# Weighted sums of a graph layer: one matmul per edge tile, seven row places, and the out-degrees summed in the same stage

### What is the reference?

```python
# layer 0: weighted sums by destination
att_exp = jnp.exp(att_raw - att_max[dst])
att_sum = jax.ops.segment_sum(att_exp, dst, num_segments=N)
att_w = att_exp / (att_sum[dst] + 1e-08)
contrib = (att_w * larvae)[:, None] * h_src
pressure = jax.ops.segment_sum(contrib, dst, num_segments=N)
...
# layer 2: six GCN blocks of this kind
deg = jax.ops.segment_sum(jnp.ones_like(dst, dtype=jnp.float32), dst, num_segments=n)
dis = jnp.where(deg > 0, jax.lax.rsqrt(jnp.maximum(deg, 1.0)), 0.0)
msg = xw[src] * (dis[src] * dis[dst])[:, None]
out = jax.ops.segment_sum(msg, dst, num_segments=n)
```

### Which lines change?

The rows of a tile are laid out as 67 adjacent columns (33 high, 33 low, a one), so that one matmul serves an eighth of a tile; they have seven places, and the visit ranges are loaded into registers every 14 tiles instead of every two. Two windows of the counts are loaded with each tile into seven places and summed by identity matmuls into the out-degrees there; the sums in the first GCN go away. Layer 2's own load of the counts is issued by ScalarE in the linear stage, after the linear's weights have landed.

```diff
+WL = 7
+RW = 2 * (D + 1) + 1
-def weighted_sums(nc, g, raw, G, me, sums):
+def weighted_sums(nc, g, counts, raw, G, me, sums):
...
-        rows = t.sb("rows", [P, SL, JP, 3, D + 1], F16)
+        rows = t.sb("rows", [P, WL, JP, RW], F16)
+        pair = t.sb("pair", [P, WL, 2, KW], F16)
+        acc, pd = t.ps("acc", [P, SB * 512]), t.ps("pd", [P, KW])
...
+            @block.sync
+            def _(e):
+                def step(i, s, last):
+                    tt = i * RS + s
+                    e.wait_ge(s_dused, 2 * tt + 2)
+                    e.dma_start(pair[:, s % WL, :, :].rearrange("p a n -> p (a n)"),
+                                counts[:, ds(tt * 2, 2), :].rearrange("p a n -> p (a n)")).then_inc(s_ld[s % WL], 16)
+                pairs(e, step, RS)
...
             @block.scalar
             def _(e):
...
                     e.wait_ge(s_wg, tt + 1)
-                    e.wait_ge(s_rfree, tt + 1)
+                    e.wait_ge(s_lo, tt + 1)
+                    e.wait_ge(s_rused, tt + 1)
...
             @block.tensor
             def _(e):
...
-                    e.wait_ge(s_lo, i * SL + s + 1)
+                    e.wait_ge(s_ld[s % WL], 16 * (i * (RS // WL) + s // WL) + 16)
+                    for k in range(2):
+                        e.matmul(pd[:, :], g.ident16[:, :], pair[:, s % WL, k, :], start=False, stop=False,
+                                 skip_group_check=True).then_inc(s_dused, 1)
+                    e.wait_ge(s_lo, tt + 3)
                     with own.loop(NB, s) as b:
...
                         for j in range(JP):
-                            one = oh[:, ds(h, 1), j, :].rearrange("p a n -> p (a n)")
-                            e.matmul(acc[:, ds(b * (2 * D), 2 * D)], one, rows[:, s, j, 0:2, 0:D], start=False,
-                                     stop=False, skip_group_check=True)
-                            m = e.matmul(acd[:, ds(b, 1), 0:3].rearrange("p a k -> p (a k)"), one, rows[:, s, j, :, D],
-                                         start=False, stop=False, skip_group_check=True)
+                            m = e.matmul(acc[:, ds(b * P, RW)], oh[:, ds(h, 1), j, :].rearrange("p a n -> p (a n)"),
+                                         rows[:, s % WL, j, :], start=False, stop=False, skip_group_check=True)
                         m.then_inc(s_oused, 1)
                         vo.up()
                     e.wait_ge(s_oused, vo.now() + MR)
-                    e.sem_inc(s_rfree, 1)
+                    e.sem_inc(s_rused, 1)
...
@@ gcn @@
-                    if s_ct is not None:
-                        for x in range(sum(WG[:k]), sum(WG[:k]) + w):
-                            m = e.matmul(pd[:, :], g.ident16[:, :], CT[:, x, :, :].rearrange("p b n -> p (b n)"),
-                                         start=(x == 0), stop=(x == NW - 1), skip_group_check=True)
...
@@ linear @@
+                if then_load is not None:
+                    e.wait_ge(s_ld, nload)
+                    then_load(e)
...
@@ residual_gcn @@
-        load_counts(nc, dr, CT, s_ct)
...
-        linear(nc, g, "enc1_res", h, D, a["Wres_enc1"], a["bres_enc1"], Bv)
+        linear(nc, g, "enc1_res", h, D, a["Wres_enc1"], a["bres_enc1"], Bv, then_load=lambda e: load_counts(e, dr, CT, s_ct))
```

More of the change, by code:

```diff
@@ L842, in _ @@
                              skip_group_check=True).then_inc(s_pm, 1)
-def weighted_sums(nc, g, raw, G, me, sums):
+WL = 7
+RW = 2 * (D + 1) + 1
+def weighted_sums(nc, g, counts, raw, G, me, sums):
     bf = mybir.dt.bfloat16
-    SB = -(-NB * 2 * D // 512)
+    SB = -(-NB // 4)
     with stage_tools(nc, "weigh") as t:
-        s_z, s_w, s_wg, s_hi, s_lo, s_oh, s_oused, s_rfree, s_sum, s_ev, s_turn = (t.sem(n) for n in (
-            "zeros", "weights", "weighed", "high", "low", "onehot", "onehot_used", "rows_used", "summed", "copied", "turn"))
+        s_z, s_w, s_wg, s_hi, s_lo, s_oh, s_oused, s_rused, s_sum, s_ev, s_turn, s_dused = (t.sem(n) for n in (
+            "zeros", "weights", "weighed", "high", "low", "onehot", "onehot_used", "rows_used", "summed", "copied", "turn",
+            "counts_used"))
+        s_ld = [t.sem(f"counts_loaded{k}") for k in range(WL)]
         zero = t.sb("zero", [1, 512], bf)
-        wg, scaled = t.sb("wg", [P, SL, JP, D + 1]), t.sb("scaled", [P, SL, JP, D + 1])
-        rows = t.sb("rows", [P, SL, JP, 3, D + 1], F16)
+        wg, scaled = t.sb("wg", [P, 2, JP, D + 1]), t.sb("scaled", [P, 2, JP, D + 1])
+        rows = t.sb("rows", [P, WL, JP, RW], F16)
         oh = t.sb("oh", [P, MR, JP, P], F16)
-        high = t.sb("high", [P, NB, 2 * D])
-        den = t.sb("den", [P, NB, 4])
-        acc, acd = t.ps("acc", [P, SB * 512]), t.ps("acd", [P, NB, 4])
+        high = t.sb("high", [P, NB, RW])
+        pair = t.sb("pair", [P, WL, 2, KW], F16)
+        acc, pd = t.ps("acc", [P, SB * 512]), t.ps("pd", [P, KW])
         with nc.Block() as block:
+            @block.sync
[6 more added lines that the diff above has]
+                pairs(e, step, RS)
             @block.vector
@@ L862, in _ @@
                 e.memset(zero[:, :], 0.0).then_inc(s_z, 1)
-                e.memset(rows[:, :, :, 2, :], 1.0).then_inc(s_z, 1)
+                e.memset(rows[:, :, :, RW - 1:RW], 1.0).then_inc(s_z, 1)
                 e.tensor_tensor(me[:, :], raw[:, :], me[:, :], ALU.subtract).then_inc(s_w, 1)
@@ L868, in _ @@
                 e.wait_ge(s_w, 3)
-                vo, own = Count(e, "weigh_onehots", VISITS), Range(e, "weigh_v", SL)
+                e.sem_inc(s_lo, 2)
+                vo, own = Count(e, "weigh_onehots", VISITS), Range(e, "weigh_v", RS)
                 def weigh(tt, s):
                     e.wait_ge(s_hi, tt * 2 + 2)
-                    e.tensor_tensor(wg[:, s, :, :], G[:, ds(tt * JP, JP), :], bcast(me[:, ds(tt * JP, JP)].unsqueeze(2), [P, JP, D + 1]),
-                                    ALU.mult).then_inc(s_wg, 1)
+                    e.tensor_tensor(wg[:, s % 2, :, :], G[:, ds(tt * JP, JP), :],
+                                    bcast(me[:, ds(tt * JP, JP)].unsqueeze(2), [P, JP, D + 1]), ALU.mult).then_inc(s_wg, 1)
                 def step(i, s, last):
-                    tt = i * SL + s
+                    tt = i * RS + s
                     if s == 0:
-                        own.load(g.pair_blocks, i * SL, s_turn)
-                    if not last or s == 0:
-                        weigh(tt + 1, 1 - s)
+                        own.load(g.pair_blocks, i * RS, s_turn)
+                    if not last or s < RS - 1:
+                        weigh(tt + 1, s + 1)
                     e.wait_ge(s_hi, tt * 2 + 6)
-                    e.scalar_tensor_tensor(rows[:, s, :, 1, :], rows[:, s, :, 0, :], -LOW, scaled[:, s, :, :],
-                                           ALU.mult, ALU.add).then_inc(s_lo, 1)
+                    e.scalar_tensor_tensor(rows[:, s % WL, :, D + 1:2 * D + 2], rows[:, s % WL, :, 0:D + 1], -LOW,
+                                           scaled[:, s % 2, :, :], ALU.mult, ALU.add).then_inc(s_lo, 1)
                     with own.loop(NB, s) as b:
@@ L894, in _ @@
                 weigh(0, 0)
[L895 to L900, removed]
+                pairs(e, step, RS)
+                e.wait_ge(s_ev, 1)
+                e.scalar_tensor_tensor(sums[:, :, :], high[:, :, D + 1:2 * D + 2], 1.0 / LOW, high[:, :, 0:D + 1],
+                                       ALU.mult, ALU.add).then_inc(s_w, 1)
+                e.tensor_copy(g.deg[:, :], high[:, :, RW - 1]).then_inc(s_w, 1)
+                e.tensor_reduce(g.deg_out[:, :], pd[:, :].rearrange("p (b n) -> p b n", n=WD), X, ALU.add).then_inc(s_w, 1)
                 e.wait_ge(s_w, 6)
+                e.tensor_scalar(g.deg_out[:, :], g.deg_out[:, :], 2.0, None, ALU.mult).then_inc(s_w, 1)
+                e.wait_ge(s_w, 7)
             @block.scalar
@@ L911, in step @@
                 def step(i, s, last):
-                    tt = i * SL + s
+                    tt = i * RS + s
                     e.wait_ge(s_wg, tt + 1)
-                    e.wait_ge(s_rfree, tt + 1)
-                    e.activation(rows[:, s, :, 0, :], wg[:, s, :, :], ACT.Copy).then_inc(s_hi, 1)
-                    e.activation(scaled[:, s, :, :], wg[:, s, :, :], ACT.Copy, scale=LOW).then_inc(s_hi, 1)
-                pairs(e, step)
+                    e.wait_ge(s_lo, tt + 1)
+                    e.wait_ge(s_rused, tt + 1)
+                    e.activation(rows[:, s % WL, :, 0:D + 1], wg[:, s % 2, :, :], ACT.Copy).then_inc(s_hi, 1)
+                    e.activation(scaled[:, s % 2, :, :], wg[:, s % 2, :, :], ACT.Copy, scale=LOW).then_inc(s_hi, 1)
+                pairs(e, step, RS)
                 e.wait_ge(s_sum, 1)
-                e.activation(high[:, :, :], acc[:, 0:NB * 2 * D].rearrange("p (b f) -> p b f", f=2 * D), ACT.Copy).then_inc(s_ev, 1)
-                e.activation(den[:, :, :], acd[:, :, :], ACT.Copy).then_inc(s_ev, 1)
```

(42 more changed lines are left out.)

### What does the profiler show before the change?

The page is one execution under the profiler, slowest core; times in us unless marked ns, Lnnn a source line. Parts: engine busy times, 40 slices in busy tenths (PEclk is TensorE's granted clock), DMA queues, the critical chain, the costliest instruction groups (busy, mean ns, idle before and its releaser), DMA issues. The chain is left out here.

```text
span 5068.9 us, 93316 instructions
## 1 busy us (share of the span) xinstructions
PE 3592.5 (71%) x19488; PEld 1835.0 (36%) x19489; DVE 3380.0 (67%) x6936; ACT 1962.2 (39%) x3402; POOL 2345.8 (46%) x2369
## 2 busy tenths in 40 slices
PE   1788888998254344444456757748999999988887
PEld 0222222222243122222335434425555555543335
DVE  5777767766676677878882242247777777778882
ACT  1244556665122455555551011114555555640001
POOL 1777777750000777777750000017777777730000
PEclk9789999999555655666665878859999999999995
DMA  1111111110000211111113000013333333322220
GB/s 27 24 29 31 33 34 36 35 33 25 23 0 2 57 29 31 30 29 29 30 26 160 2 3 2 2 40 106 106 106 107 107 108 104 103 68 60 60 60 11
DMA packets 243567, 241.84 MB, mean 48 GB/s; under 512 B 114711, under 2 KB 183512, under 8 KB 242544
## 3 DMA queue, kind: packets, MB, share of 16 engines
q1 hardware_dynamic: 166736, 141.76, 9.4%
q0 software_dynamic: 75264, 77.62, 7.2%
q10 hardware_dynamic: 1440, 21.12, 1.0%
HBM read 180.20 MB, written 60.08 MB: 47 GB/s over the span
## 5 line engine op out<-in xcount | busy, mean ns | idle before, releaser
L546 POOL DMA_INDIRECT products_slots<-table,edges_src_i x784 | 741.8, 946 | 786.1 <-POOLq L84 547.4
L546 POOL DMA_INDIRECT flow_rows<-table,l_src_i x784 | 832.5, 1062 | 286.3 <-issue 250.0
L546 POOL DMA_INDIRECT l_G<-table,edges_src_i x784 | 763.7, 974 | 333.6 <-issue 238.6
L1147 PE MATMUL products_acc<-products_parts,products_oh 128*128 128x288 f16 x1952 | 443.4, 417 | 562.2 <-DVE products_oh L1074 562.2
L1777 PE MATMUL flow_acc<-flow_srcs,flow_hl 128*128 128x512 f16 x3136 | 701.4, 382 | 0.0
L1671 DVE TENSOR_SCALAR flow_srcs<-l_ids,l_src_f 128x2048 f16<-128x2048 f16 x784 | 533.1, 745 | 4.8 <-PE flow_acc L1777 0.3
L1147 PEld LDWEIGHTS products_acc<-products_parts,products_oh 128*128 x1952 | 267.0, 137 | 738.6 <-issue 603.4
L420 DVE TENSOR_SCALAR logit_offs<-early_cell,early_off 128x128 f16 x976 | 268.4, 275 | 327.2 <-PE logit_acc L508 207.1
L461 ACT ACTIVATE logit_r<-logit_z,logit_bias 128x512 f32<-128x512 f32 x392 | 247.6, 683 | 524.3 <-PE logit_z L492 524.3
L492 PE MATMUL logit_z<-logit_r,logit_w_edge 128*128 128x512 f32 x784 | 423.9, 667 | 11.5 <-issue 8.0
L1777 PEld LDWEIGHTS flow_acc<-flow_srcs,flow_hl 128*128 128x128 f16 x3136 | 300.4, 98 | 354.3 <-issue 9.8
(11 more groups left out here) (419 smaller groups left out, 5655.6 us busy)
## 6 DMA issues: line engine op xcount, KB each, us to landing
flow_dstb<-dst SPq DMA_DIRECT2D x98, 256.0 KB
hidden<-flow_hl SPq DMA_DIRECT2D x98, 256.0 KB
back_hl<-hidden SPq DMA_DIRECT2D x98, 256.0 KB, 2.6
counts<-logit_row SPq DMA_DIRECT2D x196, 100.0 KB
l_CT<-counts ACTq DMA_DIRECT2D x6, 3200.0 KB, 29.3
l_G<-table,edges_src_i POOLq DMA_INDIRECT x784, 2.4
products_slots<-table,edges_src_i POOLq DMA_INDIRECT x784, 2.3
flow_rows<-table,l_src_i POOLq DMA_INDIRECT x784
```

The lines of the kernel that those rows point to most:

```text
L546: e.indirect_dma_start(place(u, j), None, table, bass.IndirectOffsetOnAxis(ap=g.src_i[:, c:c + 1].bitcast(U32), axis=0)).then_inc(landed(u ...
L1147: m = e.matmul(acc[:, ds(h, 1), q, 0:width].rearrange("p a f -> p (a f)"), oh[:, ds(h, 1), j, :].rearrange("p a n -> p (a n)"), parts[:, k ...
```

### What were the times without the change?

| what | value |
|---|---|
| the three runs | 5073.0, 5076.18, 5076.59 us |
| the profiled execution | 5070.91 us, span 5068.9 us |
| busy: PE, DVE, ACT, POOL | 3592.5, 3380.0, 1962.2, 2345.8 us |
| mean granted TensorE clock | 0.811 of full speed |
| granted clock, 1321 to 1640 us (weighted sums) | 0.50 |
| granted clock, 2776 to 2790 us; 2790 to 2858 us (first GCN) | 0.58; 1.00 |
| DMA, 2726 to 2776 us (counts' load) | 402 GB/s, engines 0.96 busy |

### What was predicted before the run?

The prediction took the two row places to bound the old weighted-sum loop and VectorE the new one. Its terms, -40 there and -34 in the first GCN, sum to -74 us: 5003 us, range 4984 to 5028.

### What happened to the run time?

Faster: a run takes 1.7% less time than it did.

The changed kernel takes 4986.41 us, the median of four runs (4978.85 to 4997.43), against 5074.59 us (5064.95 to 5076.59) for the kernel before on the same chip (four runs): 0.9832 of it, with a 95% interval from 0.9807 to 0.9856. That is 88 us less; 5003 was forecast, with a range of 4984 to 5028.

The account below looks back on a forecast made before the run.

Parts of the forecast that it names:

- The loop as a ring through the row places: Weighted-sum loop, 302.5 us: with two places a tile's rows wait for the tile two before; seven places gain about 40 us.
- VectorE as the new pace, 2.31 us a tile: Weighted-sum loop after the change: VectorE paces it, 98 x 2.31 + 24 x 1.35 = 259 us.
- The counts' matmuls inside TensorE's idle time: Weighted sums: two 400-column matmuls a tile, about 0.35 us each, 0.7 us a tile, mostly inside time TensorE stands idle.
- The first GCN, 34 + 1 us: First GCN: 196 dense matmuls leave TensorE, 34 us, and about 1 us of VectorE; 1 us returns in the weighted sums.
- The counts' later load, 0 within 4 us: Layer 2: counts load some 5 us later, the linear ends early, the first aggregation starts about when it did.
- The strongest way to the other side: Weighted-sum loop: in-order TensorE becomes the ring, 69 us are added, only the 34 gained, giving 5111 us; slower 0.04.

### Why was the prediction right, and where its reasons were wrong?

The main cause of the 88 us: TensorE's stream of instructions in the weighted sums, which set that loop's pace before and after, was made shorter, by 49.5 us in the loop and 47.4 in the stage as a whole, and 196 dense matmuls left the first GCN, 36.4 us. Both were forecast as gains (40 and 34; taken off 5076.18 they give 5002, written 5003), and the time, 4986.41 us, lay inside the range at its lower end. That the loop's gain was sized nearly right (40 against 49.5) is luck: its mechanism was wrong.

**The loop as a ring through the row places: wrong.** The prediction took ScalarE's 225.2 us of waiting for a free row place as the pace-setter and expected seven places to break it. The step that failed was reading the longest wait as the limit. With the changed kernel set back to two places alone, its loop grew from 253.0 to 262.2 us; 302.5 was the old time. And in the trace before, 119 of 122 visits (one block of nodes in one tile) begin 1.2 us or more after the one-hot that they read was finished, so TensorE was not waiting for what a free place lets the other engines make. The limit was TensorE's own stream of instructions: matmuls, then the wait for its own last matmul, the loads of visit ranges and the loop turns. Its periods give the loop before: 98 tiles x 2.16 us, 48 range loads and turns x 1.02 us, and 24 second visits x 1.79 us make 304 us, measured 302.5. After the change 98 x 2.00 + 6 x 2.72 + 24 x 1.66 make 252 us, measured 253.0. The ring is the second limit: with two places in the changed kernel 63 visits begin 0.4 us or less after their one-hot, against one before.

**What shortened it had no term in the sum.** The old kernel with only the ranges loaded and the loop turned every 14 tiles instead of every two lost 31.6 us of its loop (270.9) and 36 us in all. In the changed kernel, loads every two tiles alone cost 18.7 us. The second matmul of each pair, counted by the prediction but not priced, is worth 18.3 us, as splitting the matmul again showed. Together the turns and the merged matmul are 31.6 + 18.3 = 49.9 us, and the loop fell by 49.5. That this fits so well is partly chance: the first was measured in the old kernel and the second in the changed one, and the 9 us of the places come on top.

**VectorE as the new pace, 2.31 us a tile: wrong twice.** Where nothing holds it VectorE needs 1.82 us from one tile's product to the next; the 2.31 was read from a stretch in which its instructions came one after the other with gaps of up to 0.12 us, where unheld they overlap. And it is not the limit: with the changed kernel left without TensorE's wait for its own last matmul at the end of each tile, and with nothing changed on VectorE, the loop fell from 253.0 to 229.1 us. That 259 us were forecast for the loop and 253.0 came is a coincidence.

**The counts' matmuls inside TensorE's idle time: right.** They take 0.33 us each at the granted clock of 0.50 (0.35 was forecast), and with them taken out again the loop was 251.5 us instead of 253.0. The idle time they fill is TensorE's hand-over from tile to tile, 0.9 us without them: the wait for its own last matmul, the signal that frees the place, and the loop's own instructions up to the next matmul. The Trainium skill, "PSUM — Partial Sum Buffer", section "Engine vs sequencer instructions", keeps apart what goes to an engine's datapath and what its sequencer does alone, semaphore operations among it; "Perfetto Trace Analysis", section "Sequencer-only Instruction (DRAIN, etc)", adds that waits and the spreading of a semaphore's update stand in no profiled duration. The trace agrees: the hand-over shows as idle time only (0.86 to 0.89 us with no matmul in it), and without the one wait, and the signal behind it, a tile of the changed kernel took 0.24 us less. How the rest of the hand-over divides was not measured.

**The first GCN, 34 + 1 us: right.** It fell by 36.4 us, from 81.1 to 44.6, and grew back to 79.3 when the sums were put back there: that kernel took 5020.96 us, 35 more than the changed one.

**The counts' later load, 0 within 4 us: right.** The linear stage started without its old wait behind the load, VectorE then waited 7.1 and 7.3 us for the last counts, and the first aggregation came 57.6 us after the layer's input where it had come after 57.3.

**The strongest way to the other side** (TensorE becomes the limit and the counts add 69 us) had its first half right. TensorE was the limit all along, but in a hand-over that the counts' matmuls overlap.

The two profiled executions differ by 89.2 us. For what 47.4 and 36.4 us leave of that, 5.4 us, the runs show no cause in the change: a later stage that the change does not touch was 6.3 us shorter, inside its spread of 13.6 us over eight kernels.

### What carries over to other kernels?

Before naming a wait as a loop's limit, add up each engine's own periods over the loop, idle time that repeats unchanged included: an engine whose matmuls show half of the time busy (50.6 of 100 us here) can set the pace with waits on its own last result, register loads and loop turns. The longest wait of another engine can then be mostly an echo: in the changed kernel, seven places against two were worth 9 us. To test a named releaser, look when the data was finished: work that was ready 1.2 us before its reader began did not hold the reader. Work that does not depend on the hand-over can be nearly free when it is put inside it, as 196 wide matmuls were here (1.5 us), but only while the hand-over lasts: with the wait at a tile's end left out, the same matmuls stood back to back with the others.

### What did the runs show of the hardware that was not expected?

The register loads of TensorE in the weighted sums, before (four registers) and after (28 registers), from the instructions of that line in each trace, 1320 to 1600 us (of the 49 loads before, 45 fall into this window):

```profile
L573 PEldq TENSOR_LOAD <-keep_pair_blocks x45: 330/334/346, 1322.3 to 1595.5; - x45
```

```profile
L573 PEldq TENSOR_LOAD <-keep_pair_blocks x7: 1873/1877/1888, 1324.0 to 1544.6; - x7
```

The loads themselves take almost the same in sum, 49 x 0.334 = 16 us and 7 x 1.877 = 13 us. Yet in the changed kernel with loads of four put back, each lengthened TensorE's idle time by 0.68 us; what makes up the rest of it was not settled. The Trainium skill, "DMA: Bandwidth & Descriptors", section "Latency and other measured facts", gives `tensor_load` a floor of about 600 ns and does not say from which memory. These loads read a table in SBUF; the trace differs, with 330 ns at the least, and the measurement decides.

A second, 3-column matmul with the same one-hot cost 0.02 us (18.3 us over 976), though the trace of that run shows it 0.19 us long, with a weight load of its own of 0.12 us: durations of instructions that overlap can't be added.
